# The last pair of batches through all eight experts, with the expert chunks between the pieces of its tail

### What is the reference?

```python
x = x + xattn(layernorm(x), ctx_1024)          # x (32, 64, 256), ctx (32, 1601, 256), 16 heads
x = x + attn(layernorm(x))                     # causal, 16 heads
# ffn, on xf = layernorm(x) as (2048, 256):
gates = softmax(xf @ w_router.T)               # 8 experts
topk_gates, topk_idx = top_k(gates, 2)
position_in_expert = cumsum(expert_mask, axis=0) - 1
expert_mask = expert_mask * (position_in_expert < 320)
topk_gates = topk_gates * keep
topk_gates = topk_gates / (topk_gates.sum(-1) + 1e-06)
hidden = silu(xf @ w_gate.T)                   # (2048, 512), the same for all experts
for e in range(8):
    y = y + combine[:, e:e + 1] * (hidden @ w_down[e].T)
x = x + y
```

### What was edited?

- The rows of the last pair are no longer scattered. Its hidden layer is computed turned, all eight experts' products are taken for its 128 tokens (`down0` to `down3`, two experts each, into PSUM tiles `x_ps` and `s_ps[2]`), and VectorE adds them to `x2` with the combine weights (`y0` to `y7`); the pair is stored by itself.
- The chunks need only the 15 pairs before it. They stand between the pieces of its tail on every engine by the table `FILL`: two ahead of the tail, the others behind its pieces up to `self_out`. The sums of the 15 pairs stand behind `hidden`, `down0`, `down1` and `down2`.
- `rows_at` is cleared in steps 0 and 1 in place of step 0. `results` is filled in steps 8 to 15 from the gate weights in place of zeros in step 0. The down weights are loaded in steps 4 to 7 in place of step 0.
- The chunks' turned rows go to `wq` and `ctx_raw`, their results to `probs[4]`.

```diff
+LAST = BP - 1
+T_PE_LAST = T_PE + ["down0", "down1", "down2", "down3"]
...
+FILL = {"begin": 2, "o_turned": 1, "on_turned": 1, "cross_out": 2, "ln2_turned": 1, "qk": 2, "v": 1, "s0": 1, "s1": 4,
+        "p_turned1": 1, "pv": 1, "at_turned": 1, "self_out": 2}
+FILL_AT = {n: [sum(list(FILL.values())[:i]) + j for j in range(FILL[n])] for i, n in enumerate(FILL)}
+SUMS_AT = dict(zip(("hidden", "down0", "down1", "down2"), range(QUADS)))
...
@@ sync @@
-                sp.dma_start(w_down[:, part, :], a["down"][part * P:(part + 1) * P, :]).then_inc(tail_weights_in, 16)
...
             def clear(part):
...
-                for n in range(part, CHUNKS + TOPK, 4):
+                for n in range(part, CHUNKS + TOPK, 8):
                     sp.dma_start(rows_at[n * P:(n + 1) * P, :], row).then_inc(rows_cleared, 16)
-                for n in range(part, TOPK * TOKENS // (2 * P), 4):
-                    sp.dma_start(results[n * 2 * P:(n + 1) * 2 * P, :].rearrange("(p r) c -> p (r c)", r=2),
-                                 row[:, 0:2 * C]).then_inc(rows_cleared, 16)
+
+            def down_weights(part):
+                sp.dma_start(w_down[:, part, :], a["down"][part * P:(part + 1) * P, :]).then_inc(down_in, 16)
...
+            def fill_results(n):
...
+                sp.dma_start(results[n * 4 * P:(n + 1) * 4 * P, :].rearrange("(p r) c -> p (r c)", r=4),
+                             w_gate[:].rearrange("p k n -> p (k n)")).then_inc(results_filled, 16)
...
             def tail_only(p):
-                sp.wait_ge(rows_out, 16 * TOPK * BP)
+                sp.wait_ge(v_filled, B * V_USES)
+                sp.wait_ge(rows_out, 16 * TOPK * LAST)
...
@@ gpsimd @@
+            def give_back(n):
+                pool.wait_ge(result_made, n + 1)
+                g.indirect_dma_start(results, bass.IndirectOffsetOnAxis(ap=goes_to[:, n:n + 1], axis=0),
+                                     made_rows(n), None).then_inc(result_out[n % 4], 16)
+
             def tail_only(p):
-                for n in T_PE:
+                pool.wait_ge(results_filled, 16 * N_FILLED)
+                for n in FILL_AT["begin"]:
+                    give_back(n)
+                for n in T_PE_LAST:
                     tail_part(n, p)
                     for d in put_off_of(n):
-                        tail_deferred(d, p)
-
-                for n in range(CHUNKS):
-                    pool.wait_ge(result_made, n + 1)
-                    g.indirect_dma_start(results, bass.IndirectOffsetOnAxis(ap=goes_to[:, n:n + 1], axis=0),
-                                         made_rows(n), None).then_inc(result_out[n % 4], 16)
+                        if d not in ("scat0", "scat1"):
+                            tail_deferred(d, p)
+                    for chunk in FILL_AT.get(n, []):
+                        give_back(chunk)
...
@@ vector @@
+                elif n.startswith("down"):
+                    j = int(n[4])
+                    for k in range(2):
+                        e = 2 * j + k
+                        done(v.scalar_tensor_tensor(out=y_sb[:], in0=down_ps[j % 2][:, k * C:(k + 1) * C],
+                                                    scalar=gate[:, 10, e:e + 1],
+                                                    in1=(x2 if e == 0 else y_sb)[:], op0=ALU.mult,
+                                                    op1=ALU.add), f"y{e}")
...
             def tail_only(p):
-                for n in T_PE:
+                for n in FILL_AT["begin"]:
+                    copy_made(n)
+                for n in T_PE_LAST:
                     tail_part(n, p)
                     for d in put_off_of(n):
                         tail_deferred(d, p)
...
+                    for chunk in FILL_AT.get(n, []):
+                        copy_made(chunk)
+                    if n in SUMS_AT:
+                        sums(SUMS_AT[n])
...
@@ tensor @@
+                elif n == "hidden" and p == LAST:
+                    for m in range(KH):
+                        ins = full(x_ps[:, m * P:(m + 1) * P], lambda k: w_gate[:, k, m * P:(m + 1) * P],
+                                   lambda k: xnT[:, k, :], KC)
+                elif n.startswith("down"):
+                    need("pool", "hid")
+                    j = int(n[4])
+                    ins = full(down_ps[j % 2][:], lambda k: hidden[:, k, :],
+                               lambda k: w_down[:, k, j * 512:(j + 1) * 512], KH)
...
             def tail_only(p):
-                for n in T_PE:
-                    tail_part(n, p)
...
+                pe.wait_ge(down_in, 16 * KH)
+
+                def chunk(n):
                     if n + 1 < CHUNKS:
                         turn(n + 1)
                     expert(n)
+
+                turn(0)
+                for n in FILL_AT["begin"]:
+                    chunk(n)
+                for n in T_PE_LAST:
+                    tail_part(n, p)
+                    for m in FILL_AT.get(n, []):
+                        chunk(m)
```

More of the change, by code:

```diff
@@ L119 @@
 T_POOL = ["rstd2", "kb00", "kb01", "kb10", "kb11", "ssub", "rstd3", "hid", "to0", "to1"]
+LAST = BP - 1
+T_PE_LAST = T_PE + ["down0", "down1", "down2", "down3"]
+T_DVE_LAST = T_DVE[:T_DVE.index("ohc")] + [
+    "keep", "msum", "kept", "gk", "gsum", "geps", "grec", "comb", "den", "sig0", "sig1", "sig2", "sig3",
+    "y0", "y1", "y2", "y3", "y4", "y5", "y6", "y7"]
+T_POOL_LAST = T_POOL[:T_POOL.index("to0")]
+FILL = {"begin": 2, "o_turned": 1, "on_turned": 1, "cross_out": 2, "ln2_turned": 1, "qk": 2, "v": 1, "s0": 1, "s1": 4,
+        "p_turned1": 1, "pv": 1, "at_turned": 1, "self_out": 2}
+FILL_AT = {n: [sum(list(FILL.values())[:i]) + j for j in range(FILL[n])] for i, n in enumerate(FILL)}
+SUMS_AT = dict(zip(("hidden", "down0", "down1", "down2"), range(QUADS)))
 T_SLOT = dict(zip(T_PE, [0, 1, 2, 3, 4, 5, 6, 7, 9, 10, 11, 12, 13, 14, 15, 17, 18]))
@@ L133 @@
     "ln3_turned": ("dve", "xnT3"), "router": ("act", "gexp"), "cumsum": ("dve", "ohc"),
-    "hidden": ("act", "hcopy"),
+    "hidden": ("act", "hcopy"), "down0": ("dve", "y1"), "down1": ("dve", "y3"), "down2": ("dve", "y5"),
+    "down3": ("dve", "y7"),
 }
@@ L270, in build @@
         rows_cleared, rows_out = sem("rows_cleared"), sem("rows_out")
+        results_filled, down_in = sem("results_filled"), sem("down_in")
         rows_in = [sem(f"rows_in{n}") for n in range(4)]
@@ L303, in tail_wait @@
                         "pool": (t_pool, T_POOL)}[who]
-            eng.wait_ge(s, p * len(names) + names.index(name) + 1)
-        N_CONST, N_SPLIT, N_WEIGHTS, N_TAIL_WEIGHTS = 17, 4, 7, 11
-        N_CLEARED = CHUNKS + TOPK + TOPK * TOKENS // (2 * P)
+            before = p * len(names)
+            if p == LAST:
+                names = {"pe": T_PE_LAST, "dve": T_DVE_LAST, "act": T_ACT, "pool": T_POOL_LAST}[who]
+            eng.wait_ge(s, before + names.index(name) + 1)
+        N_CONST, N_SPLIT, N_WEIGHTS, N_TAIL_WEIGHTS = 17, 4, 7, 7
+        N_CLEARED, N_FILLED = CHUNKS + TOPK, TOPK * TOKENS // (4 * P)
         in_rows = [t[:].rearrange("p k n -> p (k n)").bitcast(F32)[:, 0:ROW] for t in ctx_hi + ctx_lo]
-        turned = [t[:].rearrange("p k n -> p (k n)") for t in (sq, sk)]
-        made = [t[:, k] for t in (sv, so) for k in range(KC)]
+        turned = [t[:].rearrange("p k n -> p (k n)")[:, 0:HID] for t in (wq, ctx_raw)]
+        made = [probs[QUADS][:, k * C:(k + 1) * C] for k in range(4)]
         flat_pair = k_pair[:].rearrange("p k h s -> p (k h s)").bitcast(F32)
@@ L320, in build, with pairs_of @@
         turn_ps, expert_ps = s_ps[0:2], yz_ps[0:2]
+        down_ps = [x_ps, s_ps[2]]
+        y_sb = xn
+        def pairs_of(q):
+            return range(4 * q, min(4 * q + 4, LAST))
         def yz(step, it):
@@ L383, in clear @@
                     sp.wait_ge(row_ready, 2)
-                for n in range(part, CHUNKS + TOPK, 4):
+                for n in range(part, CHUNKS + TOPK, 8):
                     sp.dma_start(rows_at[n * P:(n + 1) * P, :], row).then_inc(rows_cleared, 16)
-                for n in range(part, TOPK * TOKENS // (2 * P), 4):
-                    sp.dma_start(results[n * 2 * P:(n + 1) * 2 * P, :].rearrange("(p r) c -> p (r c)", r=2),
-                                 row[:, 0:2 * C]).then_inc(rows_cleared, 16)
+            def down_weights(part):
+                sp.dma_start(w_down[:, part, :], a["down"][part * P:(part + 1) * P, :]).then_inc(down_in, 16)
+            def fill_results(n):
+                if n == 0:
+                    sp.wait_ge(tail_weights_in, 16 * N_TAIL_WEIGHTS)
+                sp.dma_start(results[n * 4 * P:(n + 1) * 4 * P, :].rearrange("(p r) c -> p (r c)", r=4),
+                             w_gate[:].rearrange("p k n -> p (k n)")).then_inc(results_filled, 16)
             def step(sp, b, c, i, main, prep, qprep, tail):
                 first = main and b == 0
+                if main and b in (0, 1):
+                    clear(4 * b)
                 if qprep:
@@ L401, in step @@
                     late_weights(0)
```

(111 more changed lines are left out.)

### Where does the old version spend its time?

The page is one execution under the profiler, slowest core; times in us unless marked ns, Lnnn a source line. Parts: engine busy times, 40 slices in busy tenths (PEclk is TensorE's granted clock), DMA queues, the critical chain, the costliest instruction groups (busy, mean ns, idle before and its releaser), DMA issues.

```text
span 1926.3 us, 57202 instructions
## 1 busy us (share of the span) xinstructions
PE 1773.2 (92%) x24240; PEld 1611.1 (84%) x24240; DVE 1096.9 (57%) x2412; ACT 860.3 (45%) x1615; POOL 693.3 (36%) x683
## 2 busy tenths in 40 slices
PE   6779999999999999999999999999999999997391
PEld 5768898989899898989999998989899998986171
DVE  4434565656557566656666575666565665653313
ACT  3334454445454455445445554554455454543020
POOL 4223334343434334342434334343434343321121
PEclk9989999999999999999999999999999999998596
DMA  6897566656556565656656464666666665641244
GB/s 151 221 315 178 124 161 146 154 142 151 145 133 160 122 163 146 154 146 155 160 135 169 121 166 118 160 160 148 149 151 151 147 155 122 161 115 47 68 127 159
DMA packets 205182, 286.89 MB, mean 149 GB/s; under 512 B 21632, under 2 KB 194048, under 8 KB 204416
## 3 DMA queue, kind: packets, MB, share of 16 engines
q1 hardware_dynamic: 192576, 263.76, 56.0%
q0 software_dynamic: 3520, 11.08, 1.7%
q10 hardware_dynamic: 8832, 8.39, 1.4%
HBM read 75.19 MB, written 25.28 MB: 52 GB/s over the span
## 4 chain that ended last, share of the span: by engine, by line
PE 83%; DMA 4%; issue 4%; DVE 4%; POOL 2%; SPq 1%; ACT 1%; DVEq 0%; POOLq 0%; ACTq 0%
PE yz_ps L1057 28%; PE s_ps L1106 10%; PE yz_ps L1089 10%; PE s_ps L1107 10%; PE o_ps L1122 9%; PE x_ps L1063 6%; PE yz_ps L1063 2%; PE x_ps L1186 2%; PE x_ps L1204 2%; DMA ctx_raw<-in_ctx_t 1%; DVE k_lo L820 1%; SPq L429 1%; PE x_ps L1161 1%; DMA results<-so,goes_to 1%; DMA k_one<-k_hi 1%
## 5 line engine op out<-in xcount | busy, mean ns | idle before, releaser
L827 DVE TENSOR_REDUCE maxima<-yz_ps 128x1 f32<-128x384 f32 (+1 forms) x1024 | 557.1, 570 | 287.5 <-PE yz_ps L1089 271.8
L673 ACT ACTIVATE probs<-s_ps 128x512 f32<-128x512 f32 (+1 forms) x832 | 479.2, 597 | 220.7 <-PE s_ps L1107 204.4
L1106 PE MATMUL s_ps<-q_pair,k_pair 128*128 128x256 f32 (+1 forms) x1664 | 451.2, 296 | 10.0 <-issue 10.0
L1107 PE MATMUL s_ps<-q_max,k_one 65*128 65x256 f32 (+1 forms) x1664 | 431.1, 284 | 0.0
L564 POOL CAST ctx_hi<-ctx_raw 128x768 fp32r<-128x768 f32 (+1 forms) x128 | 108.9, 851 | 724.9 <-DMA ctx_raw<-in_ctx_t 468.3
L1089 PE MATMUL yz_ps<-k_hi,q_hi 128*128 128x384 f32 (+1 forms) x1024 | 336.2, 363 | 21.3 <-issue 9.1
L1106 PEld LDWEIGHTS s_ps<-q_pair,k_pair 128*128 128x128 f32 (+1 forms) x1664 | 311.3, 187 | 36.3 <-issue 31.2
L1107 PEld LDWEIGHTS s_ps<-q_max,k_one 65*128 65x128 f32 (+1 forms) x1664 | 311.2, 187 | 6.8 <-issue 3.6
L685 ACT ACTIVATE k_hi<-yz_ps,bk 128x384 fp32r<-128x384 f32 (+1 forms) x256 | 152.3, 595 | 289.9 <-PE yz_ps L1057 271.4
L820 DVE SCALAR_TENSOR_TENSOR k_lo<-yz_ps,bk,k_hi 128x384 fp32r<-128x384 f32 (+1 forms) x256 | 162.6, 635 | 199.3 <-ACT k_hi L685 193.5
L566 POOL TENSOR_TENSOR ctx_lo<-ctx_raw,ctx_hi 128x768 fp32r<-128x768 f32 (+1 forms) x128 | 245.4, 1917 | 10.3
(11 more groups left out here) (160 smaller groups left out, 2149.7 us busy)
## 6 DMA issues: line engine op xcount, KB each, us to landing
ctx_raw<-in_ctx_t SPq DMA_DIRECT2D x96, 384.0 KB, 4.7
k_pair<-k_hi SPq DMA_DIRECT2D x192, 192.0 KB, 3.6
k_pair<-k_lo SPq DMA_DIRECT2D x192, 192.0 KB, 4.0
k_one<-k_hi SPq DMA_DIRECT2D x192, 192.0 KB, 4.3
q_pair<-q_hi SPq DMA_DIRECT2D x128, 128.0 KB, 3.1
ctx_raw<-in_ctx_t SPq DMA_DIRECT2D x32, 449.0 KB, 5.5
k_pair<-k_hi SPq DMA_DIRECT2D x64, 224.5 KB, 4.9
k_pair<-k_lo SPq DMA_DIRECT2D x64, 224.5 KB, 5.1
```

The lines of the kernel that those rows point to most:

```text
L673: s.activation(probs[n % PROBS][0:r, m * 512:(m + 1) * 512], s_ps[(2 * n + m) % 3][0:r, :], ACT.Exp).then_inc(probs_ready, 1)
L827: v.tensor_reduce(maxima[:, gr, j:j + 1], yz(b - 1, a_(gr, j))[:, 0:real_cols(gr)], AX.X, ALU.max).then_inc(a_reduced, 1)
L1106: mm(o, k_pair[:, m, hf, cols], q_pair[c][:, m, hf], start=True, stop=False)
L1107: ins = mm(o, k_one[:, m, hf, cols], q_max[c][:, m, hf], start=False, stop=True)
```

### How fast was the old version?

| | us |
|---|---|
| time, median of 3 runs | 1932.23 (1929.27 to 1932.42) |
| the profiled execution's own time | 1928.05 |
| its span | 1926.3 |
| TensorE busy in the span | 1773.2 (92%) |
| VectorE, ScalarE, GpSimd busy | 1096.9, 860.3, 693.3 |

### What happened to the run time?

| | before | after |
|---|---|---|
| time, median | 1931.32 us (4 runs, 1929.27 to 1932.42) | 1864.22 us (4 runs, 1857.53 to 1868.33) |
| the profiled execution's own time | 1928.05 us | 1866.71 us |
| its span | 1926.3 us | 1865.0 us |
| TensorE busy in the span | 1773.2 us (92%) | 1782.7 us (96%) |

The account below looks back on a forecast made before the run. TensorE was taken to bound the batches up to 1764 us, then tail, chunks and results in a row, with GpSimd pacing the overlapped chunks. 1932 - 30 (end) - 10 (start) gave near 1890; forecast 1889 us, range 1868 to 1910.

Parts of the forecast that it names:

- 30 us at the end: End of the kernel: chunks start without the last pair's rows and fill its tail's gaps; end near 1896, 30 us earlier.
- 10 at the start: Start of the kernel: spreading the clears and the down weights was to give back some 10 us.
- From 100 to 150 us TensorE is idle 13.7 of 50 us ... should give back some 10.: Start, DMA at 1.05: spreading the clears and 2 MB of down weights gives back some 10 us.
- The last chunk near 1848.: End: GpSimd needs 58 us for scatters and some 8 for tail steps from near 1775; last chunk near 1848 us.
- Some 18 us ... near 1870 the down products begin.: Behind the last chunk: router, hidden and gate steps cost some 18 us as before; down products begin near 1870 us.
- 14 us at full clock and 29 at half: Last pair's sixteen 128x512 down matmuls: 14 us at full clock, 29 at half; results load and most sums hide under them.
- an end at 1896: After down products and store: the end near 1896 us on the old profile's axis, 30 us earlier.
- The way to lose: End: in-order engines put each chunk's loop, some 6 us, in series with the tail; about 1975 us, chance of slower 0.03.
- The range.: Whole kernel: forecast time 1889 us, range 1868 to 1910 us.

### Why was the prediction right in kind and too small in both terms?

The direction and the two places were right. Two terms of the sum failed in size: 30 us at the end, where the traces show 42.7, and 10 at the start, where they show 18.6. A mark that all kernels have, ScalarE's first pass over the hidden layer of pair 14 (the last pair whose tail runs beside a batch), parts a span into what lies ahead of it (the start and the batches) and the end behind it: 18.6 us were won ahead of it and 42.7 behind. The main cause of the 67 us is the overlap at the end: with all twenty chunks put ahead of the last pair's tail, and nothing else changed, the kernel took 1891.8 us against 1856.5 for the changed kernel run again, so working on chunks in the waits of the tail is worth 33 us in the trace and 35 in the time. A part of this is TensorE's clock, which the prediction did not count as a gain of the overlap: alone, the tail ran at a granted clock of 0.53 and one of its products took 3.73 us; among the chunks the clock was 0.87 and the same product took 2.00. How much of the 33 us this part makes, no run shows. The start is second: with its transfers put back alone the kernel took 1881.5 us against the same 1856.5, so spreading them is worth 25 us, 17 to 22 in the traces. The rest of the end, some 10 us (177.0 us behind the mark before, 167.3 with the chunks ahead of the tail), is by subtraction what remains of the dropped round trips (the last pair's rows out to DRAM and in again, and the wait for the results to come back) after the cost of the eight experts; no run took these apart.

- *"From 100 to 150 us TensorE is idle 13.7 of 50 us ... should give back some 10."* This step failed in size: 17 to 25 us. It read one stretch, while the old start also left TensorE idle for 12.3 of the 50 us ahead of it (busy 37.66; the new start has 45.34 there). It also named 2 MB of down weights; the four transfers are 1024 KB each, 4 MB, and beside them 4 MB of zeros for `results` and half of 5.5 MB for `rows_at` left step 0. And it counted bytes only. The transfers stood in SyncE's queue ahead of the key and context moves that the next batch waits for, and issues alone can hold these back: 31 extra issues of 16 KB took 17.8 us of that queue and cost 12.8 us, 62 took 31.6 and cost 24.5. How the old start's loss divides between bytes and issues is not settled by this: by the medians 12.8 of 25.0 us come without the bytes, by the time of the load of query rows that opens step 2 some 6 of 20. That bytes had a share is likely: up to that load the old start's 42 clears and weight loads took 27.7 us of the queue, the 22 clears of the new start 15.8, and the difference of 11.9 is less than the 17.8 of the 31 small ones. No run had the bytes without the issues.
- The Trainium skill's page "DMA: Bandwidth & Descriptors", section "Issuing engines are not separate DMA queues", calls the time to initiate a DMA usually small relative to the DMA itself. For one of the 31 the trace agrees: 0.57 us of the queue (17.8 us for 31), and a median of 2.5 us until it landed. Their sum was not small, and the moves behind it waited for it.
- *"The last chunk near 1848."* Right: its copy stands at 1828.2 us, which is 1846.8 on the axis of the kernel before (the 18.6 us of the start added back). The reason was right only in part, so the hit is partly luck. The prediction let GpSimd set the pace with 20 x 2.9 us and 8 of its own. In the changed kernel the last scatters of the stage start 3.0 to 4.1 us apart, and the chain of waits runs mostly through TensorE. With half of every chunk's product left out the part behind the mark became 6 to 8 us shorter in the trace, so TensorE had a share in it, and four of GpSimd's scatters near its end stood back to back.
- *"Some 18 us ... near 1870 the down products begin."* Router, hidden and gate steps took 15.9 us (1828.5 to 1844.4), and the down products began at 1844.5, 1863.1 on the old axis. Adding 18 to 1848 gives 1866, not 1870: of these 7 us four were rounded up. The same steps took 15.9 us in the kernel before too (1803.3 to 1819.2), not 18.
- *"14 us at full clock and 29 at half"* for the sixteen down products, and an end at 1896, 26 us behind their start. This step failed in size too. From the first down product to the end took 20.5 us, not 26. The granted clock from 1850 to 1866 was 0.95, so the price at half clock did not apply: TensorE was busy 15.5 us with the sixteen products. The sums did not hide under them: products lie beside VectorE's additions and sums, which are the chain there (12.27 us busy in those 16). On the old axis the end is 1883.6, 12.4 us earlier than predicted.
- *The way to lose*, every chunk's loop in series with the tail, did not happen: the two stages took 96.2 us, against 129.5 in series.
- *The range.* All misses lay on the same side: 8.6 us at the start and 12.4 at the end by the traces, and the medians differ by 6 us more than the two profiled executions do, which no step of the prediction could know. The sum itself, 1932 - 30 - 10, gives 1892, of which the forecast made 1889. A sum whose every term is rounded to the cautious side needs a range that reaches further to the other.

### What carries over to other kernels?

A chain of short dependent steps and a stream of independent pieces are worth interleaving even where both use every engine: here 76 and 53 us became 96. To let the stream start, it paid to compute the last block in a dearer way that needs no trip through DRAM. Transfers that nobody needs soon belong out of a queue that carries the moves of the next batch; count their issues as well as their bytes, and read every stretch that they touch, not the worst one.

### What did the runs show of the hardware that was not expected?

On SyncE's queue 62 transfers of 16 KB, 1 MB in all, beside the new start's 22 clears of 5.5 MB, delayed the start as much (step 2 at 185.8 us) as the old start's 42 clears and weight loads of about 13.5 MB (184.8 and 185.5). The DMA engines were busy only 0.66 and 0.74 of the time from 50 to 100 and from 100 to 150 us, where the old start had 0.84 to 0.85 and 1.03 to 1.05. And the same kernel scattered by 14 us in one set (1848.5 to 1862.8): its opening of step 2 lay between 162.9 and 168.3 us with an unaltered start, and the way from there to the hidden layer of pair 14, the last tail beside a batch, took 1556 to 1566 us in all eight traces, so differences of some us are read from a stage, not from the span.
